# Delta rule: two sums with the identity move from GpSimd to VectorE

### What is the reference?

```python
q = q / (jnp.linalg.norm(q, axis=-1, keepdims=True) + EPS)
k = k / (jnp.linalg.norm(k, axis=-1, keepdims=True) + EPS)
alpha = jax.nn.sigmoid(h @ alpha_w + alpha_b).reshape(bsz, seq, H, DK)
beta = jax.nn.sigmoid(h @ beta_w + beta_b)

def step(s, inp):
    qt, kt, vt, at, bt = inp
    s = s * at[..., None]
    u = jnp.einsum('bhd,bhdv->bhv', kt, s)
    s = s + bt[..., None, None] * (kt[..., None] * (vt - u)[..., None, :])
    out = jnp.einsum('bhdv,bhd->bhv', s, qt)
    return (s, out)
```

### What does the change do?

`square_inverse` (`N2i`) and `off_inverse` (`MMi`) are taken out of GpSimd's order and put into VectorE's: `N2i` between the late factors and the fourth power, `MMi` in the last third of the chunk, in the first chunk behind `turned_out` and in the second behind `scaled_q`. Operands, results, semaphores and their counts are the same.

```diff
-                def square_inverse(u):
-                    pool.wait_ge(s["n2_sb"], u + 1 + START)
-                    nc.gpsimd.tensor_tensor(N2i[:], N2[:, :, 0], eye.unsqueeze(1).broadcast_to([P, HP, CH]), ALU.add).then_inc(s["n2i_sb"], 1)
-
-                def off_inverse(u):
-                    pool.wait_ge(s["mm_sb"], u + 1 + START)
-                    nc.gpsimd.tensor_tensor(MMi[:], MM[:, :, 0], eye.unsqueeze(1).broadcast_to([P, HP, CH]), ALU.add).then_inc(s["mmi_sb"], 1)
...
                         state_decay(u, 0)
                         first_inverse(u)
-                        square_inverse(u)
                         late_key_factors(p, 0)
                         state_factors(u, n, p, 0)
                         exponents(u + 1, n, p, 1)
-                        off_inverse(u)
                         key_factors(u + 1, n, p, 1)
...
                         first_inverse(u)
-                        square_inverse(u)
                         late_key_factors(p, 1)
                         state_factors(u, n, p, 1)
                         exponents(u + 1, n + 1, 1 - p, 0)
-                        off_inverse(u)
                         key_factors(u + 1, n + 1, 1 - p, 0)
...
+                def square_inverse(u):
+                    dve.wait_ge(s["n2_sb"], u + 1 + START)
+                    nc.vector.tensor_tensor(N2i[:], N2[:, :, 0], over_heads(eye), ALU.add).then_inc(s["n2i_sb"], 1)
+
+                def off_inverse(u):
+                    dve.wait_ge(s["mm_sb"], u + 1 + START)
+                    nc.vector.tensor_tensor(MMi[:], MM[:, :, 0], over_heads(eye), ALU.add).then_inc(s["mmi_sb"], 1)
...
                         late_factors(u, n, p, 0)
+                        square_inverse(u)
                         fourth_power(u)
...
                         turned_out(u, 1, n)
+                        off_inverse(u)
                         query_key_factors(u + 1, n, p, 1)
...
                         late_factors(u, n, p, 1)
+                        square_inverse(u)
                         fourth_power(u)
...
                         scaled_q(m, 1 - p)
+                        off_inverse(u)
                         norm_and_conv(m + 1)
```

### What does the profiler show before the change?

One profiled execution on the slowest core, in us unless ns is written; L12 is line 12 of the kernel. 1 busy time (PEld: TensorE's weight loads), 2 busy tenths in 40 slices (PEclk: granted clock), 3 DMA queues, 4 the chain that ended last, 5 costly groups with the idle time before them and its releaser, 6 DMA issues. The chain is left out here.

```text
span 4972.3 us, 149167 instructions
## 1 busy us (share of the span) xinstructions
PE 4087.4 (82%) x66016; PEld 2717.0 (55%) x66017; DVE 2290.4 (46%) x3437; ACT 1944.8 (39%) x2842; POOL 1426.8 (29%) x1335
## 2 busy tenths in 40 slices
PE   8887698776898843988888889888888888688865
PEld 4333243323445512877777777777777777333322
DVE  4333353332311133656655666566656665333344
ACT  2223123321111122555565556555655565211122
POOL 0000000000300021655565556555555565000000
PEclk9888899887799955999999999999999999898988
DMA  2000000002301112000000000000000000100000
GB/s 113 3 0 0 2 15 0 0 0 80 116 10 38 35 53 76 8 10 10 9 8 10 10 9 8 10 10 10 7 10 10 10 8 9 55 17 17 13 15 25
DMA packets 76385, 105.41 MB, mean 21 GB/s; under 512 B 7424, under 2 KB 58432, under 8 KB 73536
## 3 DMA queue, kind: packets, MB, share of 16 engines
q1 hardware_dynamic: 65600, 74.07, 4.4%
q10 hardware_dynamic: 7168, 14.17, 0.8%
q0 software_dynamic: 3072, 8.39, 0.5%
HBM read 68.69 MB, written 27.92 MB: 19 GB/s over the span
## 5 line engine op out<-in xcount | busy, mean ns | idle before, releaser
L589 POOL MEMSET c_zeros<- 128x256 f32 x1 | 0.3, 312 | 1210.2 <-POOLq L51 1210.2
L1441 DVE TENSOR_TENSOR d_rhs_lv<-d_qk,d_ex 128x256 f32<-128x256 f32 x386 | 242.6, 681 | 0.0
L2031 PE MATMUL f_bank<-f_y,f_w 128*128 128x512 f32 x512 | 228.4, 607 | 6.7 <-DVE f_y L2067 6.4
L1096 POOL TENSOR_TENSOR d_lhs_diag<-d_kb,d_ex 128x512 f32<-128x512 f32 x65 | 147.4, 2267 | 103.3 <-ACT d_exs L1233 98.6
L2031 PEld LDWEIGHTS f_bank<-f_y,f_w 128*128 128x128 f32 x512 | 100.5, 197 | 138.3 <-issue 127.9
L410 PE MATMUL l_bank<-y,w 128*128 128x512 f32 x256 | 130.8, 676 | 51.7 <-DVE y L452 51.7
L1714 PE MATMUL d_Y<-d_rhs_diag,d_lhs_diag 64*64 64x128 f32 x2048 | 83.7, 308 | 99.0 <-issue 53.9
L132 ACT ACTIVATE l_norm_square<-l_norm_centre 128x1024 f32<-128x1024 f32 x24 | 25.4, 1057 | 356.5 <-DVE l_norm_centre L145 356.5
L1470 DVE COPY_PREDICATED d_UQ<-d_level_masks,d_Z 128x256 f32<-128x256 uint32 x256 | 99.0, 438 | 140.2 <-issue 67.7
L1130 POOL TENSOR_TENSOR d_kqG<-d_qk,d_exs 128x1024 f32<-128x1024 f32 x64 | 152.5, 2383 | 0.0
L1668 PE MATMUL d_f<-d_rows,d_pick 64*128 64x128 f32 x1584 | 117.8, 289 | 39.8 <-DVE d_qk L1416 19.2
(11 more groups left out here) (360 smaller groups left out, 10856.0 us busy)
## 6 DMA issues: line engine op xcount, KB each, us to landing
sorted_in<-c_zeros SPq DMA_DIRECT2D x1, 5248.0 KB, 27.1
c_r_in<-sorted_in SPq DMA_DIRECT2D x40, 128.0 KB, 2.0
sorted_out<-c_r_y ACTq DMA_DIRECT2D x40, 128.0 KB, 1.7
c_gate<-in_expert_gate SPq DMA_DIRECT2D x9, 512.0 KB, 13.7
c_up<-in_expert_up SPq DMA_DIRECT2D x9, 512.0 KB, 14.4
c_down<-in_expert_down SPq DMA_DIRECT2D x9, 512.0 KB, 14.9
f_mid<-mid SPq DMA_DIRECT2D x9, 512.0 KB, 4.0
d_xb<-x SPq DMA_DIRECT2D x34, 128.0 KB, 2.5
```

The costliest lines, as they stand in the source:

```text
L1096: nc.gpsimd.tensor_tensor(lhs_diag[:], kb2[p][:, c], ex[:, 4], ALU.mult)
L1441: last = nc.vector.tensor_tensor(rhs_lv[:, l, :, j].rearrange("p h (m t) -> p h m t", t=half), blocks(qk2[p][:, c, :, j], half)[:, :, :, 1 ...
L2031: mm = nc.tensor.matmul(dst[m % 2][:], w[:, k, P * m:P * m + P], y2[:, k], start=(k == 0), stop=(k == KD - 1))
```

### How fast was the old version?

| what | value |
|---|---|
| time, median of 3 runs | 4956.14 us (4954.43 to 4956.41) |
| the profiled execution | 4974.13 us, span 4972.3 us |
| TensorE busy | 4087.4 us, 82% |
| VectorE busy | 2290.4 us, 46% |
| ScalarE busy | 1944.8 us, 39% |
| GpSimd busy | 1426.8 us, 29% |
| `N2i` on GpSimd | 64 times, 81.3 us |
| `MMi` on GpSimd | 64 times, 81.7 us |

### What was predicted before the run?

VectorE's order was taken to set the pace in the second chunk of 32 blocks: 2.0 us late less about 0.6 gives 1.4 per block, 45 us, cut to 30; predicted 4986 us, range 4940 to 5015.

### What happened to the run time?

New time over old: 1.0081, so slower.

| kernel | median | ratio to before, 95% interval |
|---|---|---|
| before | 4956.27 us (4 runs, 4954.43 to 4958.24) | |
| with the change | 4995.88 us (4 runs, 4991.02 to 5002.95) | 1.0081, 1.0063 to 1.0098 |

The change makes the kernel slower by 39.6 us, or 1.24 us for each of the 32 blocks.

A forecast was written before the change was run, and what follows sets the result against it.

The forecast's parts named there:

- Free in idle time: Second chunk of a block: VectorE takes N2i, an estimated 0.69 us, within its 3.64 us wait before the fourth-power sum.
- Taking turns: VectorE and GpSimd seem to alternate reading SBUF: two level products take 2.36 us beside GpSimd's diagonal factor, four 1.42 alone.
- The size, 2.0 us late: Second chunk: last level product or N2i waits behind kqG, putting the fourth-power sum at 3022.3 against 3020.33.
- The norm rows give back 0.6 us: Second chunk, behind the fourth-power sum: norm rows lose a wait of about 0.6 us for kH, leaving 1.4 us per block.
- The cut to two thirds: Of the 45 us loss over all blocks, only 30 us is taken, as turns need not fall that badly.
- Nothing in the first chunk: First chunk of a block: GpSimd's exponents come some microseconds earlier, but TensorE is in its own order, so no effect.
- MMi mostly given back: Second chunk, before the convolution: VectorE waits about 1.6 us for MMi's copy, mostly regained by uncontended products.
- The way to the other side: Second chunk: VectorE's products get in between, N2i fills idle time, 0.8 us per block of waits vanishes: 4930 us; faster 0.22.

### Why was the prediction right?

The prediction was 4986 us in a range of 4940 to 5015, with slower by over 0.2% as the likeliest; measured were 4995.88 us against 4956.27, slower by 0.81%.

**The main cause.** Moving the first sum (`N2i`) took away the wait for ScalarE's copy that held GpSimd back. GpSimd's SBUF work behind it (two key levels, `kH`, `kqG`) slid 3.3 to 4.1 us forward in the second chunk of a block, onto VectorE's four level products. Those took 5.65 us instead of 1.42, the sums behind them came late, and so did the scaled keys for which TensorE waits: its waits for them add up to 39.2 us after the change, against 19.2 us before. With this sum alone moved the kernel took 4992.25 us (1.0071). With both sums moved but GpSimd made to wait again, the products were back at 1.42 us and the kernel took 4964.98 us (1.0013). With nothing moved and only GpSimd's order changed so that the same work ran at the same time, it took 5014.45 us (1.0113). So it is the overlap in SBUF that costs, not the 0.68 us of VectorE's work.

**Free in idle time.** The prediction said that VectorE could do `N2i` in its 3.64 us of idle time ahead of the fourth-power sum, at 0.69 us. It takes 0.68 us, and with GpSimd held back the fourth-power sum starts no later than before (8.52 us after `U_d`, VectorE's first instruction of the chunk, in even blocks (counted from 0) and 8.02 in odd ones, against 8.82 and 8.07): free. In the change itself that idle time is used up by the waiting.

**Taking turns.** The prediction read the exclusion from a pair of products that took 2.36 us beside a GpSimd instruction where four took 1.42 us alone. That held: each of the four products ends 0.3 us behind a GpSimd instruction, the last one behind `kqG`. The Trainium skill has it in "SBUF — State Buffer", section "Who interferes with whom": a VectorE instruction with two SBUF inputs contends with a GpSimd instruction that reads SBUF, through an exclusive lock. These runs agree: the products (two SBUF inputs) went from 1.42 to 5.65 us, while the mask products that read PSUM stayed at 0.69 us beside GpSimd.

**The size, 2.0 us late.** This term was too large. The prediction put the fourth-power sum 2.0 us late; it came 0.83 us late in even blocks and 1.58 us in odd ones. The prediction added VectorE's 1.4 us in full to GpSimd's 5.1 us; in fact GpSimd's three steps took 5.61 us beside VectorE (1.61 + 1.46 + 2.54, against 1.42 + 1.27 + 2.40 before), so most of the short products cost GpSimd little, and nearly all the waiting fell on VectorE.

**The norm rows give back 0.6 us.** The step came about, at about 0.4 us. The addition on these rows takes 0.28 us in place of 0.69 (even blocks) and 0.60 (odd). What is left of VectorE's delay behind it is 0.40 us in even blocks and 1.24 us in odd ones, 0.8 us on average, where the prediction had 1.4 us and then took two thirds. The prediction had read an even block only, and most of the loss that the profile shows lies in the odd ones: their second chunks grew by 1.1 us (38.20 to 39.30), those of the even blocks by 0.3 us (35.53 to 35.81).

**The cut to two thirds.** It was made because turns need not fall that badly, and no row gave its size. The forecast of 30 us came near 39.6 in part by luck: the delay of 1.4 us was too large, and a loss in the first chunk was left out.

**Nothing in the first chunk.** Not borne out. There too the four products took longer (a median of 3.95 us against 1.42) and the fourth-power sum started 1.19 us later. In odd blocks, where the granted clock stays at 0.97 to 1.00 in the first chunk, it took 32.3 to 33.3 us before; after, 10 of 16 took 32.2 to 32.9 and 6 took 33.7 to 34.0. In each of these six TensorE stands still for 0.96 to 1.52 us amid its level products, for which the trace names no cause, and in the other ten and in the kernel before it doesn't. One of the six:

```profile
2642.09 0.85 PE L1714 MATMUL d_Z<-d_rhs_lv,d_lhs_lv 64*64 64x64 f32 x42 [1.52 <-issue]
```

In the odd blocks there were again 6 such pauses with `N2i` alone moved and 4 with GpSimd's order alone changed, and with GpSimd held back or with only `MMi` moved none. So they come with the overlap, and these chunks are part of the loss; what makes the pause stays open.

**MMi mostly given back.** Right. With only this sum moved the kernel took 4962.69 us (1.0006, interval 0.9996 to 1.0016). VectorE comes 1.6 us late to the convolution, gets back 0.9 us as its instructions no longer run beside `MMi` on GpSimd, and `M4` (the fourth-power sum of the blocks off the diagonal) ends 0.2 us behind the copy that the last product needs in any case. The new wait for `M4`, 1.0 us in each second chunk, replaces one of 0.75 us and was the best-looking wrong suspect in the profile after.

**The way to the other side.** It said that VectorE would get its products in between and 0.8 us per block would vanish. It didn't come about, but part of it could be seen: with GpSimd held back, the second chunks of even blocks in which the norm rows got in ahead of `kqG` took 34.6 to 34.8 us against 35.3 to 36.0 before, and those in which they didn't took 36.9 to 37.4.

### What carries over to other kernels?

An instruction on an engine is also a gate for all that stands behind it in that engine's order. Before moving one away, ask what its wait held back, when that work will run now, and beside what: here 0.68 us of work that fit into idle time cost 35 us (4957.5 to 4992.3) through work that nobody had moved. Read such a loss by kind of chunk, since here one kind lost 1.1 us and the other 0.3. Where VectorE and GpSimd both read SBUF, place the long GpSimd instruction where VectorE works from PSUM, with a wait if need be, and look for VectorE instructions of a constant size with two durations; a busy share that grows by more than the work that was added is the sign.

### What did the runs show of the hardware?

- The exclusion isn't fair in cost. Here four products of 0.42 us met four GpSimd instructions of 0.7 to 2.4 us, and the two engines alternated one for one: VectorE lost 4.2 us (5.65 against 1.42), GpSimd 0.5 us (5.61 against 5.09).
- A VectorE instruction with one SBUF input (the addition of a constant to the norm rows, float32) waits too: it took 0.28 us with GpSimd idle, 2.48 us when it started 0.02 us behind a GpSimd instruction of 2.35 us, and 0.44 us when it started 0.25 us ahead of one of 2.40 us. The reciprocal of the same rows was at 1.75 us in all cases, beside GpSimd as well.
- So a quarter of a microsecond in when two instructions start decided 2.5 us of a chunk (34.6 to 34.8 against 36.9 to 37.4 us).
